# Sharing the first layer's normalise blocks between ScalarE and VectorE: three and one in place of two and two

## What was changed

In the second layer ScalarE normalises blocks 0, 1 and 2 of each group, and VectorE block 3 alone. Instructions, buffers, semaphores and the order within each engine's turn are otherwise as before.

```diff
@@ second_body, VectorE @@
                     if behind:
                         after(dve, ph.inverted, behind)
                         wait(dve, ph.stored[behind.r], 16 * behind.u)
-                        for i in range(2, B):
+                        for i in range(B - 1, B):
                             last = nc.vector.tensor_scalar(fo[behind.r][:, i, :], fy[behind.r][:, i, :], frs[behind.r][:, i:i + 1], fnm[behind.r][:, i:i + 1],
                                                            ALU.mult, ALU.add)
                         last.then_inc(ph.result_dve, 1)
@@ normalise, ScalarE @@
                     after(act, ph.inverted, g)
                     wait(act, ph.stored[g.r], 16 * g.u)
-                    for i in range(2 if s == 1 else B):
+                    for i in range(B - 1 if s == 1 else B):
                         last = nc.scalar.activation(fo[g.r][:, i, :], fy[g.r][:, i, :], ACT.Identity,
                                                     scale=frs[g.r][:, i:i + 1], bias=fnm[g.r][:, i:i + 1])
                     last.then_inc(ph.result, 1)
```

## The program it belongs to

```python
x = _layernorm(x + _L0_gnn_ref(x, src, dst, W1, b1, W2, b2), axis=-1)
x = _layernorm(x + _L1_gnn_ref(x, edge_index, We1, be1, We2, be2, Wn1, bn1, Wn2, bn2), axis=-1)

def _L0_gnn_ref(...):            # two graph convolutions
    h = relu(_graphconv(x, src_idx, dst_idx, W1, b1, n))
    h = relu(_graphconv(h, src_idx, dst_idx, W2, b2, n))
    return h

def _graphconv(h, ...):          # sum of neighbours, scaled by degrees, then a matrix product
    agg = segment_sum((h * norm_src)[src_idx], dst_idx, n)
    return agg * norm_dst[:, None] @ W + b

def _layernorm(x, eps=1e-05):
    return (x - mean(x)) / sqrt(var(x) + eps)
```

## Where the time went without the edit

| | us |
|---|---|
| median of 3 runs | 1524.48 (1524.09 to 1526.42) |
| the profiled execution: time, span | 1521.91, 1520.2 |
| busy over the span: PE, VectorE, ScalarE | 1273.0 (84%), 1232.8 (81%), 954.1 (63%) |
| busy in the 100 us from 700 to 800 (second layer): PE, VectorE, ScalarE | 80.21, 92.91, 78.40 |
| DMA in that stretch | 0.85 of the 16 engines' time, 264 GB/s |
| granted TensorE clock in that stretch | 1.00 of full speed |

### One profiled run, no edit

One profiled execution on the slowest core, in us unless ns is written; L12 is line 12 of the kernel. 1 busy time (PEld: TensorE's weight loads), 2 busy tenths in 40 slices (PEclk: granted clock), 3 DMA queues, 4 the chain that ended last, 5 costly groups with the idle time before them and its releaser, 6 DMA issues.

```text
span 1520.2 us, 37498 instructions
## 1 busy us (share of the span) xinstructions
PE 1273.0 (84%) x7865; PEld 940.0 (62%) x7865; DVE 1232.8 (81%) x4705; ACT 954.1 (63%) x2653; POOL 868.3 (57%) x825
## 2 busy tenths in 40 slices
PE   0028838999999967877878849999999999999997
PEld 0022206777888756666666637777777777777774
DVE  4989977888888849999999947877777777777776
ACT  0000005777777758777777737777777777777776
POOL 1557777774000037777677557766666666666660
PEclk9999869999999999999999979999999999999998
DMA  4001125676656658888888823333333333333332
GB/s 117 0 8 26 26 49 164 214 214 204 188 190 186 196 172 253 266 263 264 263 265 264 256 81 95 108 106 106 111 110 105 104 106 104 106 106 105 111 107 72
DMA packets 156302, 220.01 MB, mean 145 GB/s; under 512 B 45380, under 2 KB 61688, under 8 KB 156256
## 3 DMA queue, kind: packets, MB, share of 16 engines
q1 hardware_dynamic: 129608, 190.52, 39.6%
q0 software_dynamic: 25344, 26.61, 7.3%
q10 hardware_dynamic: 1304, 2.41, 0.5%
HBM read 166.97 MB, written 80.45 MB: 163 GB/s over the span
## 4 chain that ended last, share of the span: by engine, by line
PE 65%; DVE 18%; issue 6%; ACT 4%; DMA 4%; SPq 1%; DVEq 1%; ACTq 1%; POOL 0%; POOLq 0%
PE pA L1251 8%; PE pD L1331 6%; PE pB L1298 6%; PE pC L1337 6%; PE pC L1339 6%; PE pB L1293 5%; PE pA L1265 4%; PE pC L1251 4%; PE pB L1303 3%; PE pB L1304 3%; PE pA L1273 3%; PE pA L1274 3%; DVE fst L1023 3%; PE pA L1203 2%; DVE fhot L1006 2%
## 5 line engine op out<-in xcount | busy, mean ns | idle before, releaser
L825 POOL DMA_INDIRECT early<-in_x_dram,sidx x196 | 213.3, 1088 | 85.0 <-issue 71.0
L825 POOL DMA_INDIRECT ga<-hs_tab,sidx x100 | 116.0, 1160 | 234.7 <-DMA hs_tab<-go 188.2
L1293 PEld LDWEIGHTS pB<-w,aT 128*128 128x128 f32 x1568 | 206.1, 192 | 23.3
L1293 PE MATMUL pB<-w,aT 128*128 128x128 f32 x1568 | 206.7, 275 | 0.0
L1131 ACT COPY aT<-pA 128x512 f32<-128x512 f32 x196 | 114.8, 586 | 89.3 <-PE pA L1251 84.1
L825 POOL DMA_INDIRECT ga<-x_tab,sidx x100 | 101.2, 1012 | 92.6 <-issue 70.1
L1083 DVE TENSOR_TENSOR aT<-pC,early 128x512 f32<-128x512 f32 x98 | 67.8, 692 | 88.2 <-PE pC L1251 88.2
L825 POOL DMA_INDIRECT late<-hs_tab,sidx x96 | 109.1, 1136 | 41.2 <-issue 41.2
L825 POOL DMA_INDIRECT late<-x_tab,sidx x96 | 96.9, 1009 | 62.4 <-issue 62.1
L1119 ACT ACTIVATE go<-early,fnm,frs 128x128 f32<-128x128 f32 x300 | 125.8, 487 | 1.9 <-DVE fnm L999 1.9
L825 POOL DMA_INDIRECT ga<-x_tab,didx x100 | 104.9, 1049 | 30.5 <-issue 30.2
(11 more groups left out here) (224 smaller groups left out, 3615.1 us busy)
## 6 DMA issues: line engine op xcount, KB each, us to landing
early<-in_x_dram SPq DMA_DIRECT2D x97, 256.0 KB
hs_tab<-go SPq DMA_DIRECT2D x50, 256.0 KB
gx<-hs_tab SPq DMA_DIRECT2D x50, 256.0 KB
x_tab<-go SPq DMA_DIRECT2D x50, 256.0 KB, 3.1
gx<-x_tab SPq DMA_DIRECT2D x50, 256.0 KB
gx<-in_x_dram SPq DMA_DIRECT2D x49, 256.0 KB
out_dram<-go SPq DMA_DIRECT2D x49, 256.0 KB, 2.5
late<-in_x_dram SPq DMA_DIRECT2D x48, 256.0 KB
```

The source lines that it names most:

```text
L825: nc.gpsimd.indirect_dma_start(out=dest, out_offset=None, in_=(x, hs_tab, x1_tab)[s][:, :], in_offset=bass.IndirectOffsetOnAxis(ap=index, ...
L1293: last = nc.tensor.matmul(pB[g.b][:, i * P:(i + 1) * P], aT[g.b][:, i * P:(i + 1) * P], (w1 if s == 0 else w2)[:, :], start=False, stop=i ...
```

## Expected

The prediction took a loop of waits through VectorE, TensorE and ScalarE to bound the second layer. 46 pairs of groups times 0.145 us add 6.7 us, giving 1531 us, between 1527 and 1537 us.

## Measured

About level: a run takes 0.48% more time than it did.

| | before | after |
|---|---|---|
| median of 6 runs, us | 1524.32 (1520.74 to 1527.10) | 1531.99 (1530.99 to 1532.67) |
| the profiled execution: time, span, us | 1521.91, 1520.2 | 1532.25, 1530.4 |
| busy from 700 to 800 us: PE, VectorE, ScalarE, us | 80.21, 92.91, 78.40 | 78.17, 85.49, 88.31 |

The kernel is slower by 7.7 us: the ratio is 1.0048, with a 95% interval of 1.0034 to 1.0062. ScalarE is now the fuller engine, and neither it nor VectorE is full.

A forecast was written before the change was run, and what follows sets the result against it.

The forecast's parts named there:

- A loop through VectorE, TensorE and ScalarE sets the pace, one turn for two groups.: Second layer: waits run from VectorE's one-hot rows through TensorE's sums to ScalarE's root and back, 6.49 us a turn.
- The third block puts the root off by 0.39 us, VectorE's one block less gives back 0.25 us, and a turn becomes 0.14 to 0.15 us longer.: Second layer's loop: ScalarE normalises before its root, adding 0.39 us; VectorE's one-hot rows come about 0.25 us sooner.
- 46 of the 49 pairs run at this pace, so the sum is 6.7 us.: Second layer: some 46 pairs of groups lose 0.145 us each, 6.7 us; the layer's start waits for gathers instead.
- ScalarE does not become the limit; its waits for TensorE's sums have room for the block.: Second layer: ScalarE waited 0.70 us per group for sums, so 0.39 us more fits in on average.
- The first and third passes do not change.: Outside the second layer: the passes before and after it stay as they were.
- The way to the other side: VectorE's own turn sets the pace, and the time falls to 1500.5 us.: Second layer: root always early enough, 98 times 0.245 us come off, about 1500.5 us; chance of faster 0.06.

## Review

### Why the prediction was right

The main cause: ScalarE takes its instructions in order, and the third normalise block stands in that order ahead of the root for which VectorE's reciprocal waits. With only this block moved behind the root, and the same work on each engine, the kernel took 1512.7 us instead of 1532.0; the kernel before took 1523.1 beside it. The block put the root off by 0.39 us in each turn, and one block less gave VectorE back only 0.26 us.

- *A loop through VectorE, TensorE and ScalarE sets the pace, one turn for two groups.* Right. Read from ScalarE's copies of TensorE's sums, one for each group, it took 6.540 us a pair of groups before; the change made it 6.672. With one block taken from VectorE and given to nobody it was 6.335, with a third block added on ScalarE and VectorE's two kept it was 6.923, so both engines lie on it.
- *The third block puts the root off by 0.39 us, VectorE's one block less gives back 0.25 us, and a turn becomes 0.14 to 0.15 us longer.* Right in sign and nearly in size. In the traces the root came 0.39 us later behind the first normalise (1.18 against 0.79), VectorE's normalise held up its next instruction 0.26 us less (0.23 against 0.49), and the pace lost 0.132 us. In time, the block added on ScalarE alone cost 16.7 us, the block taken from VectorE alone gave 9.3 us, and the whole change cost 7.7.
- *46 of the 49 pairs run at this pace, so the sum is 6.7 us.* The count is right and the sum slightly low. From its fifth copy to its last, 46.5 pairs of groups, the layer lost 6.4 us, a little less than forecast. A term was missing: from the last copy to the end of the layer's last store it took 13.29 us instead of 12.45. These two make 7.3 us of the 7.7. The two errors went opposite ways, so it is partly luck that the sum came within 1 us.
- *ScalarE does not become the limit; its waits for TensorE's sums have room for the block.* Right: the wait fell from 0.70 to 0.38 us per group and did not vanish. The same instructions with the root ahead of the normalise ran in 1505.4 us, so ScalarE was not full at 1532 us.
- *The first and third passes do not change.* Right: the third took 634.4 us against 634.3, and the first differed by 1.0 us, within the 1.6 us by which it differs among kernels that share it.
- *The way to the other side: VectorE's own turn sets the pace, and the time falls to 1500.5 us.* It did not happen. VectorE was 93% busy, but its wait for the root grew from 10.4 to 24.2 us in the 240 us looked at, which used up most of what it had been relieved of. Only with the root moved ahead of the normalise, and two blocks on each engine, did VectorE come to 97% and nearly set the pace by itself. Three and one in that order ran in the same time (1505.4 against 1505.8 us): ScalarE was then 96% busy, and though the median turn was shorter by 0.16 us a pair, a few long turns, with TensorE waiting for rows in the same stretch, took most of that back. No run tested how the missing gain divides.

The Trainium skill, Perfetto Trace Analysis, section "Optimizing Scalar/DVE Operations", says that offloading some work to ScalarE may make sense if VectorE is saturated. Here, with VectorE 93% busy, the measurement sets its limit: the offload made the kernel 0.48% slower as long as the work stood ahead of the root, and 0.60% faster than before behind it.

The Trainium skill, ScalarE: Activation LUTs, section "What ACT_TABLE_LOAD costs", gives an activation with immediate scale and bias 186 ns and 0.833 ns per element, about 93 ns more for each per-partition operand, and an overlap of about 93 ns back to back. An estimate from it for 128 elements with two such operands is 479 ns, and 386 ns from one to the next; the traces agree, with 487 ns for one and 0.39 us for a third block.

### What to carry to other kernels

Before moving work from a busy engine to a freer one, follow the chain of waits through both: an instruction counts on the receiving engine if anything on the chain stands behind it in that engine's order, however much idle time the engine has. Count the turn of the loop in groups, since a pipeline that works ahead spreads one turn over several, and compare what goes in with what comes out. If the receiving engine has idle time, put the moved work behind the instruction that others wait for; the order was worth more here (1532.0 to 1505.4 us with three and one) than the share.

### What the runs showed of the hardware

At the start of the second layer TensorE's granted clock differed between kernels. The busy time of the kernel after from 550 to 570 us (start and end, length, then PE, PE's weight loads, VectorE, ScalarE and GpSimd, granted clock, DMA share, GB/s):

```profile
550.00:560.00 10.00, 2.56 (x8) 1.92 (x8) 1.14 (x4) 0.00 (x0) 5.89 (x6) 0.66 0.62 180
560.00:570.00 10.00, 9.11 (x43) 7.95 (x43) 3.33 (x14) 3.91 (x11) 7.15 (x8) 0.65 0.47 143
```

TensorE had been busy for 2.56 of 10 us, waiting for the first rows, and then worked at a mean of 0.65 of full speed. The chain of waits of the kernel after shows the four products of one sum at either of the clock's levels, 1.2 and 2.4 GHz:

```profile
562.21 1.71 PE pA L1251 x4
...
571.90 0.88 PE pA L1251 x4
```

From 560 to 570 us the kernel before was granted 1.00, though its TensorE had been busy for only 2.82 of the 10 us ahead. The kernel with a third block added on ScalarE alone had 1.00, and the one with a block taken from VectorE alone 0.56. With the root ahead of the normalise it was 0.85 with three and one and 0.61 with two and two; with only the third block behind the root it was 0.75. The clock follows neither engine's share of the blocks, and no run shows why the rise came late in some. So the time from ScalarE's first copy of the layer to its fifth, 12.46 us after (560.34 to 572.80) against 10.93 before (559.02 to 569.95), differs for a reason that does not follow the change. It is likely part of why the two profiled executions lie 10.3 us apart and the medians 7.7; with one trace of each kernel that isn't shown.
